# A transformer layer's software pipeline: values ahead of PV in a third buffer, expert masks reordered, first steps reordered

**Trace summary.** One profiled execution on the slowest core, in us unless ns is written; L12 is line 12 of the kernel. 1 busy time (PEld: TensorE's weight loads), 2 busy tenths in 40 slices (PEclk: granted clock), 3 DMA queues, 4 the chain that ended last, 5 costly groups with the idle time before them and its releaser, 6 DMA issues.

```text
span 441.2 us, 18766 instructions
## 1 busy us (share of the span) xinstructions
PE 404.7 (92%) x7827; PEld 353.8 (80%) x7827; DVE 361.7 (82%) x966; ACT 263.5 (60%) x554; POOL 171.3 (39%) x306
## 2 busy tenths in 40 slices
PE   7798879899999999999999999999999999999755
PEld 3787768697989889897979898898979797988624
DVE  4688448789888888898898888888988988989776
ACT  7555636484856748484848567484848484556321
POOL 4469514271635435171616354351717150311010
PEclk9999989999999999999999999999999999999989
DMA  7410664939292937658392919377584829100000
GB/s 235 146 27 21 201 112 155 173 125 215 84 229 58 252 69 235 108 173 168 116 221 87 230 52 253 70 224 120 158 184 145 185 69 234 43 4 14 1 14 25
DMA packets 84276, 57.76 MB, mean 131 GB/s; under 512 B 7776, under 2 KB 76256, under 8 KB 84064
## 3 DMA queue, kind: packets, MB, share of 16 engines
q1 hardware_dynamic: 82848, 56.51, 51.3%
q10 hardware_dynamic: 1344, 0.06, 0.3%
HBM read 31.31 MB, written 24.77 MB: 127 GB/s over the span
## 4 chain that ended last, share of the span: by engine, by line
PE 55%; DVE 30%; issue 7%; ACT 5%; DMA 2%; SPq 1%; POOL 1%; DVEq 0%; POOLq 0%; ACTq 0%
DVE MXR L1703 10%; PE MX L557 9%; PE SC L557 8%; PE MX L563 6%; PE SC L563 6%; DVE XM L1853 5%; DVE MK L1841 4%; PE BA L535 3%; PE BA L537 3%; PE BA L536 3%; ACT PT L1108 2%; DVE OT L1661 2%; DVE MH L1717 2%; PE BB L535 2%; DMA SEL<-in_sel 2%
## 5 line engine op out<-in xcount | busy, mean ns | idle before, releaser
L1703 DVE TRANSPOSE_TENSOR_REDUCE MXR<-MX 128x16 f32<-128x512 f32 x256 | 176.5, 703 | 39.5 <-PE MX L563 35.5
L1108 ACT ACTIVATE PT<-SC 128x512 f32<-128x512 f32 x248 | 142.0, 600 | 34.4 <-PE SC L563 31.2
L557 PE MATMUL MX<-Z,K 128*128 128x128 f16 (+1 forms) x1056 | 103.0, 218 | 9.3 <-DVE MXR L1703 3.6
L557 PE MATMUL SC<-Z,K 128*128 128x128 f16 x992 | 96.2, 217 | 3.1 <-ACT PT L1108 2.8
L557 PEld LDWEIGHTS MX<-Z,K 128*128 128x128 f16 x1056 | 64.9, 98 | 18.1 <-DVE MXR L1703 12.0
L563 PE MATMUL MX<-R,TZ 128*128 128x64 f16 x1354 | 69.5, 192 | 0.0
L557 PEld LDWEIGHTS SC<-Z,K 128*128 128x128 f16 x992 | 62.3, 97 | 7.7 <-ACT PT L1108 6.2
L563 PE MATMUL SC<-R,TZ 128*128 128x64 f16 x1270 | 65.3, 192 | 0.0
L2040 POOL TENSOR_SCALAR OC<-OC 128x256 f16<-128x256 f32 x14 | 5.7, 404 | 135.5 <-DVE OC L1686 135.5
L563 PEld LDWEIGHTS MX<-R,TZ 128*128 128x128 f16 x1354 | 56.6, 97 | 0.0
L563 PEld LDWEIGHTS SC<-R,TZ 128*128 128x128 f16 x1270 | 53.3, 97 | 0.0
(11 more groups left out here) (281 smaller groups left out, 868.0 us busy)
## 6 DMA issues: line engine op xcount, KB each, us to landing
turned_q<-QA SPq DMA_DIRECT2D x28, 512.0 KB, 4.3
R<-turned_q SPq DMA_DIRECT2D x56, 256.0 KB, 5.7
K<-wide_k SPq DMA_DIRECT2D x14, 384.0 KB, 6.6
flat_q<-QK SPq DMA_DIRECT2D x28, 128.0 KB, 2.0
Z<-flat_q SPq DMA_DIRECT2D x56, 64.0 KB, 3.6
wide_k<-QK SPq DMA_DIRECT2D x14, 192.0 KB, 2.0
XF<-in_x SPq DMA_DIRECT2D x16, 128.0 KB, 4.9
XB<-in_x SPq DMA_DIRECT2D x16, 128.0 KB, 4.6
```

The source lines that it names most:

```text
L557: last = mm(o[:, :, split:QR], keys_of, moving[:, :, split:QR], start=g == 0 and not split, stop=g == NG - 1 and not groups, skip_group_ch ...
L1108: copy(PT[:, rt, :, QR * lb:QR * lb + QR], score_bank(bt, n)[:, :].rearrange("p (h l) -> p h l", h=NH), ACT.Exp, scale=SCALE).then_inc(s_e ...
L1703: v.tensor_reduce(MXR[:, rt, :].rearrange("p (j g b) -> p g j b", j=4, b=8)[:, :, :, lb], MX[n % 2][:, :].rearrange("p (h l) -> p h l", l= ...
```

**Timings so far.**

| | us |
|---|---|
| median of three runs (442.12 to 444.28) | 443.8 |
| profiled execution, its time | 443.0 |
| its span in the trace | 441.2 |
| TensorE matmul busy | 404.7 (92%) |
| VectorE busy | 361.7 (82%) |
| ScalarE busy | 263.5 (60%) |
| GpSimd busy | 171.3 (39%) |
| mean granted TensorE clock | 0.992 |

**Computes.**

```python
q, k, v = proj(Wq, bq), proj(Wk, bk), proj(Wv, bv)      # on layernorm(x)
attn = einsum('bhld,bhrd->bhlr', q, k) * scale
dist = clip(arange(L)[None, :] - arange(L)[:, None], -64, 8) + 64
rel = einsum('bhld,lrd->bhlr', q, dist_emb[dist]) * scale
out = einsum('bhlr,bhrd->bhld', softmax(attn + rel), v)
x = x + out.reshape(B, L, H) @ Wo.T + bo
h = layernorm(x)
sel, rw = argmax(h @ gate_w.T), sigmoid(max(h @ gate_w.T))
for e in range(8):
    xs = h * (rw * (sel == e))[:, None]
    y = y + (xs @ w_up[e].T * silu(xs @ w_gate[e].T)) @ w_down[e].T
x = x + y
```

**Change tried.** In the loop, the values of i1 are projected ahead of PV of m1 instead of behind it, into bank MX[0] instead of PO, and their SBUF buffer VS has three copies instead of two. On VectorE the masked rows of the first token half (`rows_mask(m2, 0)`) follow `masks` at once, `hidden_masks` comes after both halves, and the statistics of norm 1 for i3 come at the head of the step instead of among the maxima; the load of x for them is issued a step earlier. The down product is issued as two halves with a max chunk between. Ahead of the loop, the selection matrices SEL and SEL4 have a semaphore each, SEL4's load is issued ahead of the table's, the keys go before the relative blocks, the loads of R for batch 2 go ahead of those of the maxima for batch 1, and the first max chunks of batch 2 go ahead of the first score chunks of batch 1.

```diff
-        VS = [sb(f"VS{p}", [P, NT, NH, QR], F32) for p in range(2)]
+        VS = [sb(f"VS{p}", [P, NT, NH, QR], F32) for p in range(3)]
...
-            return BC if bt.b < 2 else PO
+            return BC if bt.b < 2 else PO if bt.b == 2 else MX[0]
...
             sp.dma_start(SEL[:], sel).then_inc(s_sel, 16)
+            sp.dma_start(SEL4[:], sel4).then_inc(s_sel4, 16)
...
-            sp.dma_start(SEL4[:], sel4).then_inc(s_sel, 16)
...
-                if nxt3.there():
-                    load_xf(nxt3)
+                if nxt4.there():
+                    load_xf(nxt4)
...
             load_z(x2)
+            load_r(x2)
             load_m(x1, range(4))
-            load_r(x2)
...
+                    if bt.b > 2:
+                        pe.wait_ge(s_v, bt.count(1, 1))
...
-                elif bt.b > 1:
+                elif bt.b == 2:
                     pe.wait_ge(s_ot, bt.by(-2).count(2, 1))
+                elif bt.b > 2:
+                    pe.wait_ge(s_tr, bt.by(-1).count(NCH, NCH - 1))
...
-                        pe.wait_ge(s_sel, 32)
+                        pe.wait_ge(s_sel, 16)
...
                 score_chunk(m1, 14)
+                x_turn(i2)
                 score_chunk(m1, 15)
-                x_turn(i2)
+                values(i1)
                 experts(m2)
                 max_turn(i0)
                 pv(m1, 0)
                 pv(m1, 1)
-                values(i1)
                 gate_up(m2, 0)
...
-                down(m2)
+                down_half(m2, 0)
                 max_chunk(i1, 9)
+                down_half(m2, 1)
...
+            keys(x0, 1)
+            keys(x0, 0)
+            keys_far(x0)
             relative_block(x0, 0, 0)
             relative_block(x0, 0, 1)
-            keys(x0, 1)
-            keys(x0, 0)
             relative_block(x0, 0, 2)
             relative_block(x0, 0, 3)
-            keys_far(x0)
...
             values(x2)
+            max_chunk(x2, 0)
+            max_chunk(x2, 1)
             score_chunk(x1, 0)
+            x_turn(x3)
             score_chunk(x1, 1)
-            x_turn(x3)
+            max_chunk(x2, 2)
             score_chunk(x1, 2)
+            project_qk(x3)
+            max_chunk(x2, 3)
             score_chunk(x1, 3)
-            max_chunk(x2, 0)
-            project_qk(x3)
+            max_chunk(x2, 4)
             project_out(x0)
...
+                ln1_stats(i3)
                 max_cut(i0)
                 max_scale(i0)
+                ln1_aggregate(i3)
                 masks(m2)
-                hidden_masks(m2)
+                rows_mask(m2, 0)
                 out_turn(m1, 0)
-                rows_mask(m2, 0)
                 out_turn(m1, 1)
                 rows_mask(m2, 1)
+                hidden_masks(m2)
                 out_norm(m1)
...
-                ln1_stats(i3)
                 maxima(i1, 6)
                 hidden_mask(m2)
-                ln1_aggregate(i3)
...
-            for k in range(4):
+            relative_table()
+            for k in range(5):
                 relative_block(k)
-            relative_table()
-            relative_block(4)
```

More of the change, by code:

```diff
@@ L209, in build @@
         s_sel = sem("s_sel")
+        s_sel4 = sem("s_sel4")
         s_tab = sem("s_tab")
@@ L359, in kf_bank @@
         def kf_bank(bt):
-            return SC[0] if bt.b == 0 else BB
+            return BA if bt.b == 0 else BB
         block = ctx.enter_context(nc.Block())
@@ L467, in step_all @@
             def step_all(trip, u):
-                cur, nxt3 = Batch(trip, u), Batch(trip, u + 3)
+                cur, nxt4 = Batch(trip, u), Batch(trip, u + 4)
                 load_m(cur, (2, 3))
@@ L510, in _ @@
             load_r(x3)
+            load_xf(Batch(0, 5))
             run(sp, step_all)
@@ L618, in relative_block @@
             def relative_block(bt, half, j):
+                if bt.b == 0 and half == 0:
+                    if j == 0:
+                        pe.wait_ge(s_sel4, 16)
+                    if j == 3:
+                        pe.wait_ge(s_qk16, 2)
                 if bt.b == 0 and half == 1:
[L621 to L624, removed]
+                    pe.wait_ge(s_rdirect, 1 if j == 3 else j + 2)
                 if bt.b == 1 and half == 0:
@@ L651, in keys_far @@
                 pe.wait_ge(s_qk16, bt.count(2, 2))
-                if bt.b == 0:
-                    pe.wait_ge(s_rdirect, 1)
                 if bt.b == 1:
@@ L678, in pv @@
                 if half == 0:
-                    if bt.by(1).there() and bt.b > 0:
+                    if bt.b == 1:
                         pe.wait_ge(s_v, bt.by(1).count(1, 1))
-                    elif ends(bt):
+                    elif bt.b > 1:
                         pe.wait_ge(s_ot, bt.by(-1).count(2, 1))
@@ L694, in pv @@
                             h = 4 * (2 * half + gg) + j
-                            last = mm(pv_bank(bt, half)[32 * j:32 * j + 32, L * gg:L * gg + L], VS[bt.par][:, rt, h, :],
+                            last = mm(pv_bank(bt, half)[32 * j:32 * j + 32, L * gg:L * gg + L], VS[bt.b % 3][:, rt, h, :],
                                       PT[:, rt, h, :], start=rt == 0, stop=rt == NT - 1,
@@ L755, in x_turn @@
                     pe.wait_ge(s_qk16, 2)
+                    pe.wait_ge(s_kf, 1)
                 if 1 < bt.b < 4:
@@ L797, in down, with down_half @@
                 down_tile(bt, 1).then_inc(s_dn_full, 1)
+            def down_half(bt, t):
+                if not bt.there():
+                    return
+                if t == 0:
+                    pe.wait_ge(s_hm, bt.count(2, 2))
+                last = down_tile(bt, t)
+                if t == 1:
+                    last.then_inc(s_dn_full, 1)
             def down_last(t):
@@ L1016, in _ @@
             values(x2)
+            max_chunk(x2, 0)
+            max_chunk(x2, 1)
             score_chunk(x1, 0)
+            x_turn(x3)
             score_chunk(x1, 1)
-            x_turn(x3)
+            max_chunk(x2, 2)
             score_chunk(x1, 2)
+            project_qk(x3)
+            max_chunk(x2, 3)
             score_chunk(x1, 3)
-            max_chunk(x2, 0)
-            project_qk(x3)
+            max_chunk(x2, 4)
             project_out(x0)
[L1025 to L1038, removed]
+            for n in range(4, 9):
+                score_chunk(x1, n)
+                max_chunk(x2, n + 1)
             x2_turn(x0)
[L1040 to L1043, removed]
+            for n in range(9, 11):
+                score_chunk(x1, n)
+                max_chunk(x2, n + 1)
             logits(x0)
+            score_chunk(x1, 11)
             max_chunk(x2, 12)
-            score_chunk(x1, 11)
+            score_chunk(x1, 12)
             max_chunk(x2, 13)
-            score_chunk(x1, 12)
             max_chunk(x2, 14)
@@ L1223, in values @@
                     return
-                if bt.b < 2:
-                    act.wait_ge(s_ones, 2)
+                if bt.b < 3:
+                    act.wait_ge(s_ones, (2, 2, 3)[bt.b])
                 act.wait_ge(s_v_full, bt.count(1, 1))
-                if (due := bt.by(-2).count(2, 2)) is not None:
+                if (due := bt.by(-3).count(2, 2)) is not None:
                     act.wait_ge(s_pv_full, due)
-                copy(VS[bt.par][:, :, :, 0:C],
+                copy(VS[bt.b % 3][:, :, :, 0:C],
                      v_bank(bt)[:, 0:NT * D].rearrange("p (t h c) -> p t h c", t=NT, c=C), ACT.Copy).then_inc(s_v, 1)
@@ L1368, in _ @@
             qk_first()
-            values(x0)
             queries(x0, 0)
@@ L1373, in _ @@
             keys_far(x0)
+            values(x0)
             turned_x1(x1)
@@ L1397, in _ @@
             exps(x1, 0)
+            turned_x1(x3)
             exps(x1, 1)
-            turned_x1(x3)
             exps(x1, 2)
-            exps(x1, 3)
             qk(x3)
-            for n in range(4, 9):
+            for n in range(3, 7):
                 exps(x1, n)
             spread_queries(x3)
+            for n in range(7, 10):
+                exps(x1, n)
             turned_x2(x0)
-            for n in range(9, 12):
-                exps(x1, n)
+            exps(x1, 10)
+            exps(x1, 11)
             weight_tanh(x0)
@@ L1924, in _ @@
                 maxima(x0, n)
-            maxima(x1, 0)
             max_cut(x0)
             max_scale(x0)
-            for n in range(1, 5):
+            for n in range(0, 5):
                 maxima(x1, n)
@@ L1942, in _ @@
             out_back(x0)
-            maxima(x2, 0)
+            for n in range(0, 5):
+                maxima(x2, n)
             attended(x0)
-            maxima(x2, 1)
+            maxima(x2, 5)
             ln2_stats(x0)
-            maxima(x2, 2)
+            maxima(x2, 6)
             ln2_aggregate(x0)
-            for n in range(3, 7):
-                maxima(x2, n)
+            maxima(x2, 7)
+            maxima(x2, 8)
             norm2(x0)
-            for n in range(7, 11):
-                maxima(x2, n)
+            maxima(x2, 9)
```

(9 more changed lines are left out.)

**Forecast.** TensorE was taken to bound the loop, busy 116.45 of 120 us. Gains of 4.5 + 1 + 1 + 0.8 = 7.3 us, taken as 6.8, gave 437.0 us, with a range of 432.0 to 441.5.

**Effect.** The kernel needs nearly the same time, 0.41% more.

The changed kernel takes 445.72 us (median of 20 runs, 443.86 to 447.55), against 443.64 us of the kernel before in its 20 runs. The ratio is 1.0041, with a 95% interval of 1.0021 to 1.0060. A small loss, about 0.4%, stands where a gain of 1.5% was forecast. The profiled execution took 446.59 us, with a span of 444.7 us.

A forecast was written before the change was run, and what follows sets the result against it.

The forecast's parts named there:

- move into a stretch where VectorE waited for TensorE anyway: In the loop: statistics of norm 1, moved to the step's head, fill VectorE's waiting time; no cost in the sum.
- The loop: Gain of 4.5 us over thirteen steps, from shorter waits for masked rows and for maxima.
- all 5.2 us of the gate product's waits: Gate and up products' 14 waits for masked rows, 5.2 us in total; nearly all should go.
- the latter would shrink by 1 us: In the loop, max chunks' 3.6 us wait for earlier maxima loses about 1 us, with the split down product.
- Ahead of the loop: Gains before the first loop step: 1 us selection matrices, 1 us R of batch 2, 0.8 us clock.
- 1 for the selection matrices: Ahead of the loop: of TensorE's 1.8 us wait, about 1 us reaches the end, through separate semaphores.
- 1 for R (the relative operands) of batch 2: Ahead of the loop: loads start about 2.4 us sooner, the first max chunk also asks sooner; 1 us gained.
- The clock's term: Ahead of the loop: 0.8 us gained from the clock that fell to 0.86 behind the wait for R.
- The way to the other side: Longer idling for R at batch 2, slower clock, 0.4 us wait per step: 447 us; slower by over 0.5%: chance 0.06.

**Why the prediction was wrong.**

I forecast 437.0 us against the 443.8 measured at the time; the changed kernel took 445.72, against 443.64 in as many runs of the kernel before.

**The step that failed** was that the norm statistics "move into a stretch where VectorE waited for TensorE anyway" and so cost nothing; the sum had no term for them. That looked at VectorE's time alone and not at what the statistics read. At the head of the step they need x of a batch three ahead. The program issues the first such load, for batch 5, behind all the transfers of batch 3, at 77.65 us, and it lands 6.5 us later. VectorE stands 6.68 us, everything behind the statistics in its list with it, and the gate product of TensorE stands 5.0 us. **This one wait in the first loop step is the main cause of the measured outcome.** With that load alone issued at 57.1 us and nothing else touched, the changed kernel takes 440.55 us against 444.5 of the kernel before beside it (ratio 0.990, interval 0.9858 to 0.9941). The statistics alone, put at the head in the kernel before, cost 2.05% (453.71 us). With them back in their old place in the changed kernel it takes 441.1 us. Against the kernel before beside each, the changed kernel goes from 0.4% slower to 1.0% faster, some 6 us. Without the stall it is then faster, as forecast, but by 4 us and not by 6.8.

**The clock adds to the stall.** In the traces the changed kernel's span is 6.7 us longer than with the load sooner, of which the idle wait is 5.0. The rest is slow clock, as its windows show:
```profile
84.00:88.00 4.00, 0.00 (x0) 0.00 (x0) 3.62 (x17) 0.38 (x1) 0.00 (x0) 0.96 0.06 12
88.00:92.00 4.00, 3.97 (x40) 3.83 (x41) 3.93 (x11) 0.28 (x1) 0.00 (x0) 0.62 0.20 58
```
TensorE did nothing from 84 to 88 us, and its granted clock was 0.62 on average in the next 4 us, so about 4 x 0.38 = 1.5 us of full-speed work was lost; 5.0 + 1.5 is 6.5 of the 6.7 us. The sum is rough: the changed kernel was also 0.7 us behind before the stall (its transpose of the maxima of batch 2 starts at 78.89 us, for 78.23). With the load sooner the clock is 1.00 in both windows. The Trainium skill's page "TensorE: Matmul & The Clock Gate", section "What's actually happening", names two states, 1.2 GHz after idling and 2.4 GHz when busy. The trace agrees: in the kernel with the statistics alone the window from 92 to 96 us has exactly 0.50.

**The loop** was put at 4.5 us and gave about half. From batch 3 to batch 15 the changed kernel wins 2.15 us; with the load sooner it wins 2.28 (288.02 against 290.30). I had charged all 5.2 us of the gate product's waits to the steady loop. The waits of TensorE from 100 to 420 us in the kernel before hold only 2.8 of them, since one of 2.0 us lies in the tail:
```profile
PE PO L695 <- issue: 3.7, 14, 1.0
PE BA L535 <- DVE XM L1853: 2.8, 12, 0.4
```
and in the same stretch of the changed kernel:
```profile
PE SC L559 <- ACT PT L1118: 1.4, 8, 0.3
PE PO L699 <- issue: 1.4, 2, 1.0
PE MX L559 <- DVE MXR L1714: 1.4, 9, 0.2
PE BA L537 <- DVE XM L1864: 0.7, 2, 0.6
```
The mechanism fits: with the masked rows sooner, 2.1 us of their waits are gone. A second gain, 2.3 us of short waits at the head of PV, I had not counted. No run makes either move alone, so which edit brings which gain is argued from the names of the waits. The waits of the score chunks for ScalarE and of the max chunks for VectorE gave some back: 0.2 became 1.4 us, and 0.8 became 1.4. I had forecast that the latter would shrink by 1 us.

**Ahead of the loop** I counted 2.8 us: 1 for the selection matrices, 1 for R (the relative operands) of batch 2, 0.8 for the clock behind that wait. Before the stall, TensorE starts the transpose of the maxima of batch 2 0.70 us sooner in the changed kernel than in the kernel before (78.89 us for 79.59), 1.36 with the load sooner and 2.14 with the statistics put back. The wait for the selection matrices went, and the maxima of batch 0 come 1.7 us sooner, but other steps of the start moved too, so its share is not shown. This gain ends at R of batch 2. Its loads are issued at 50.30, 50.05 and 48.67 us in these three traces, the first max chunk of batch 2 starts 9.0, 8.7 and 9.1 us later (9.2 in the kernel before), and from there to the transpose it takes 19.6, 19.5 and 19.7 us. So the time at which R is issued decides what is won, and it differs by 1.6 us between executions of the same start. In the changed kernel that chunk starts 3.0 us sooner than before (59.28 us for 62.30), but TensorE is also free for it 3.2 us sooner, so the wait did not shrink: 2.9 us for 2.7. In the other two traces it was 2.5 and 1.7. The clock's term did not come: in windows of 4 us from 60 to 76 us all four traces lose about 1.7 us to it, only at different places (0.87 and 0.71 from 60 to 68 us in the kernel before; 0.57 from 60 to 64 in the changed one; 0.84 and 0.74 from 68 to 76 with the load sooner). A new wait of 2.1 us for the cut rows of norm 2 came up ahead of the loop.

**The way to the other side** that I named, a longer wait for R with the clock behind it and 0.4 us more in each step, was not the cause, though its 447 us lie near the 445.72 measured; that is luck. The wait for R was 0.2 us longer, and the median step of the loop 0.24 us shorter (24.02 us for 24.26). With the old order of the chunks of batch 2 restored (score chunks of batch 1 first), the kernel got slower still, 449.94 us.

**The tail** lost 0.64 us in the changed kernel, all of it behind the last norm 2, and it is the clock. In every trace the clock falls once or more in that stretch. In the kernel before it fell while TensorE made products that only fill its idle time:
```profile
424.00:428.00 4.00, 3.98 (x23) 1.34 (x23) 2.28 (x12) 1.76 (x5) 0.00 (x0) 0.59 0.01 2
428.00:432.00 4.00, 1.80 (x30) 1.64 (x30) 3.73 (x10) 0.04 (x1) 0.00 (x0) 0.98 0.00 0
```
and in the changed kernel a little later, on the gate products, of which one takes 0.31 us there and 0.22 in the kernel before:
```profile
427.00:431.00 4.00, 2.64 (x23) 0.95 (x20) 2.46 (x14) 1.76 (x5) 0.00 (x0) 1.00 0.01 2
431.00:435.00 4.00, 2.31 (x23) 2.34 (x24) 3.22 (x6) 0.00 (x0) 0.00 (x0) 0.67 0.00 0
```
The wait for the masked rows reads 2.6 us in place of 2.0 because the filling products ended sooner. With the load sooner the tail is like that of the changed kernel, with the statistics put back like that of the kernel before. These are single executions, and no run shows that the place of the statistics decides it.

**What to carry to other kernels.**

An instruction that is moved ahead in an engine's list takes its inputs' arrival with it, and everything behind it waits for that too. So follow each input of a moved instruction back to the issue of its transfer, and do that for the first pass of a loop separately, since its transfers are ordered by the code ahead of the loop and not by the body. And read a wait's total within the stretch that is to be changed: a sum over the span can hold one long wait that lies elsewhere.

**What the runs showed of the hardware.**

A load of x of 128 KB took 6.50 us to land when issued right behind 4 x 256 KB of R; the 16 such loads of that run took 2.2 to 6.9 us, with a median of 5.1. A TensorE stall of 5.0 us went with 6.7 us more of span between two traced executions. One of 7.6 us, in the kernel before with only the statistics moved, ended at 91.96 us; the clock was 0.53 from 88 to 92 us, 0.50 from 92 to 96 and 0.69 from 96 to 100. At the start of batch 2 the clock took about 1.7 us of full-speed work between 60 and 76 us in each of four traces, on whatever work stood there.
